# A recommender tower: weight loads interleaved with table loads, dense sets moved one step, and last sets of 64, 32, 32 samples regrouped as 96 and 32

### What is the reference?

```python
e = stack([tbl_f[ids[:, f]] for f in range(32)], axis=1)     # 512 x 32 x 256
dots = einsum('bnd,bmd->bnm', e, e)
z = dots[:, iu, ju]                                          # pairs i < j, 496 of them
h = concatenate([z, dense_ctx], axis=1)                      # 512 x 512
h = maximum(h @ W_top1 + b_top1, 0.0)                        # 512 x 512
h = maximum(h @ W_top2 + b_top2, 0.0)                        # 512 x 256
y = h @ W_top3                                               # 256 x 1
```

### What does the change do?

The order of the loads is changed: the ids of the picked tables come one table at a time, just ahead of their table, and the weights of layer 1 go out in pairs of blocks between the later table loads. The second and third dense sets have each step one unit sooner. The copies of the dots of spreads 3 to 5 stand in one unit instead of two. The last sets are 96 samples, done in portions like the large ones but in the second bank, and 32 in strips. The waits now count by the style of the sets. The last of the new set's four clips on ScalarE stands behind the copies of the last unit's dots.

```diff
-BATCHES = [(0, 8), (8, 8), (16, 8), (24, 4), (28, 2), (30, 2)]
-DENSE_SETS = 3
+BATCHES = [(0, 8), (8, 8), (16, 8), (24, 6), (30, 2)]
+STYLE = ["dense", "dense", "dense", "dense", "quad"]
+HOME = [0, 0, 0, 0, 3]
 PLACE = {}
-for n_ in range(6):
+for n_ in range(7):
     PLACE.setdefault(4 * n_ + 4, []).append((n_, 0))
-    PLACE.setdefault(4 * n_ + 5, []).append((n_, 1))
-PLACE[28] = [(6, 0), (6, 1)]
+    PLACE.setdefault(4 * n_ + (5 if n_ < 3 else 4), []).append((n_, 1))
 PLACE[30] = [(7, 0), (7, 1)]
-PIECES = {8 * b_ + 10 + n_: (b_, n_) for b_ in range(DENSE_SETS) for n_ in range(6)}
+PIECES = {8 * b_ + (10 if b_ == 0 else 9) + n_: (b_, n_) for b_ in range(3) for n_ in range(6)}
...
+def until(b, **each):
+    return sum(each.get(style, 0) for style in STYLE[:b])
...
                     sp.wait_ge(low_done, f - RAW + 1)
+                sp.dma_start(picked_sb[:, f, :],
+                             picked_ids[f, :].partition_broadcast(P)).then_inc(picked_here[f], 16)
                 sp.dma_start(raw[:, f % RAW, :, :], picked_tables[f]).then_inc(raw_here[f % RAW], 16)
...
-            sp.dma_start(picked_sb[:, 0, :], picked_ids[0, :].partition_broadcast(P)).then_inc(picked_here, 16)
             load_table(0)
...
-            sp.dma_start(picked_sb[:, 1:, :], picked_ids[1:, :].partition_broadcast(P)).then_inc(picked_rest_here, 16)
-            for f in range(1, RAW):
-                load_table(f)
-            for j in range(JO):
-                sp.dma_start(w1[:, j, :], w1_in[:, j, :]).then_inc(w1_here, 16)
-            sp.dma_start(w2[:, :, :], w2_in).then_inc(w2_here, 16)
+            load_table(1)
...
             for i in range(0, SINGLE_ROWS, AT_ONCE):
-                if i % (2 * AT_ONCE) == 0 and i // (2 * AT_ONCE) + RAW < len(PICKED):
-                    load_table(i // (2 * AT_ONCE) + RAW)
+                n = i // AT_ONCE
+                if n % 2 == 0 and n // 2 + RAW < len(PICKED):
+                    load_table(n // 2 + RAW)
+                if n < JO // 2:
+                    for j in (2 * n, 2 * n + 1):
+                        sp.dma_start(w1[:, j, :], w1_in[:, j, :]).then_inc(w1_here, 16)
+                if n == JO // 2:
+                    sp.dma_start(w2[:, :, :], w2_in).then_inc(w2_here, 16)
...
-                if u == 29:
-                    take_part(3)
-            clip_h2(2)
-            clip_h1(3)
-            take_y(2)
+            clip_piece(3, 0)
             place_dots(8, 0)
             place_dots(8, 1)
-            clip_h2(3)
-            take_y(3)
-            take_part(4)
+            clip_piece(3, 1)
+            clip_piece(3, 2)
             take_embT(UNITS - 1)
-            clip_h1(4)
             place_dots(9, 0)
             place_dots(9, 1)
+            clip_piece(3, 3)
+            take_part(4)
+            clip_h2(3)
+            clip_h1(4)
+            take_y(3)
             clip_h2(4)
-            take_part(5)
             take_y(4)
-            clip_h1(5)
-            clip_h2(5)
-            take_y(5)
...
-                if u == 29:
-                    layer1_strips(3)
-                if u == 30:
-                    gather_strips(3)
-                    layer3(2)
+            layer1_piece(3, 0)
             u = UNITS - 1
             transposes(u, (0,))
             gram(u - 1)
+            layer1_piece(3, 1)
+            transposes(u, (1,))
+            layer1_piece(3, 2)
+            transposes(u, (2,))
+            layer1_piece(3, 3)
+            gram(u)
             layer2(3)
-            transposes(u, (1,))
+            layer1_strips(4)
             layer3(3)
-            layer1_strips(4)
-            transposes(u, (2,))
             gather_strips(4)
-            gram(u)
             layer2(4)
-            layer1_strips(5)
             layer3(4)
-            gather_strips(5)
-            layer2(5)
-            layer3(5)
```

More of the change, by code:

```diff
@@ L134, in build_program @@
         rows_ready = sem("rows_ready")
-        picked_here = sem("picked_here")
-        picked_rest_here = sem("picked_rest_here")
+        picked_here = [sem(f"picked_here{n}") for n in range(len(PICKED))]
         slot_row_here = sem("slot_row_here")
@@ L171, in banks @@
         def banks(b):
-            if b < DENSE_SETS:
-                return [mlp_ps[0], mlp_ps[0]]
-            return [mlp_ps[1], mlp_ps[1]] if b == DENSE_SETS else own[b - DENSE_SETS - 1]
+            return [[mlp_ps[0]] * 2, [mlp_ps[1]] * 2, own[0], own[1]][HOME[b]]
         def part_ps(b, h):
-            at = HIDDEN1 // 2 * h if b == DENSE_SETS else 0
+            at = HIDDEN1 // 2 * h if STYLE[b] == "pair" else 0
             return banks(b)[h][:, at:at + HIDDEN1 // 2]
@@ L182, in h1_ps @@
             n = UNIT * BATCHES[b][1]
-            at = n * (m if b <= DENSE_SETS else m % 2)
+            at = n * (m % 2 if STYLE[b] == "quad" else m)
             return banks(b)[m // 2][:, at:at + n]
@@ L187, in h2_ps @@
             n = UNIT * BATCHES[b][1]
-            at = n * m if b <= DENSE_SETS else 0
+            at = 0 if STYLE[b] == "quad" else n * m
             return banks(b)[m][:, at:at + n]
@@ L309, in take_part @@
             def take_part(b):
-                if b == DENSE_SETS:
-                    act.wait_ge(part_done, 1)
-                    act.activation(part_sb[:, :], mlp_ps[1][:, :], ACT.Copy).then_inc(part_act, 1)
+                if STYLE[b] == "pair":
+                    act.wait_ge(part_done, until(b, pair=1, quad=2) + 1)
+                    act.activation(part_sb[:, :], banks(b)[0][:, :], ACT.Copy).then_inc(part_act, 1)
                 else:
-                    act.wait_ge(part_done, 2 * (b - DENSE_SETS))
+                    act.wait_ge(part_done, until(b, pair=1, quad=2) + 1)
                     act.activation(part_sb[:, 0:HIDDEN1 // 2], part_ps(b, 0), ACT.Copy).then_inc(part_act, 1)
@@ L321, in clip_piece @@
             def clip_piece(b, m):
-                act.wait_ge(h1_done, M1 * b + m + 1)
+                act.wait_ge(h1_done, until(b, dense=4, pair=1, quad=2) + m + 1)
                 clip(b, m).then_inc(h1_act, 1)
             def clip_h1(b):
-                act.wait_ge(h1_done, M1 * DENSE_SETS + (1 if b == DENSE_SETS else 2 * (b - DENSE_SETS)))
-                for m in range(M1 if b == DENSE_SETS else 2):
+                act.wait_ge(h1_done, until(b, dense=4, pair=1, quad=2) + 1)
+                for m in range(M1 if STYLE[b] == "pair" else 2):
                     last = clip(b, m)
@@ L332, in clip_h2 @@
                 n = UNIT * BATCHES[b][1]
-                act.wait_ge(h2_done, b + 1 if b <= DENSE_SETS else 2 * b - DENSE_SETS)
-                for m in range(M2 if b <= DENSE_SETS else 1):
+                act.wait_ge(h2_done, until(b, dense=1, pair=1, quad=2) + 1)
+                for m in range(1 if STYLE[b] == "quad" else M2):
                     last = act.activation(h2T[:, m, 0:n], h2_ps(b, m), ACT.Relu, bias=b2[:, m:m + 1])
@@ L359, in _ @@
                     take_pick(f, c)
-                if u in PIECES and u < UNITS - 2:
+                if u in PIECES:
                     b, n = PIECES[u]
@@ L438, in one_hots @@
             def one_hots(f):
-                dve.wait_ge(picked_here if f == 0 else picked_rest_here, 16)
+                dve.wait_ge(picked_here[f], 16)
                 if f >= SPLIT:
@@ L456, in take_part @@
             def take_part(b):
-                dve.wait_ge(part_done, 2 * (b - DENSE_SETS) + 1)
+                dve.wait_ge(part_done, until(b, pair=1, quad=2) + 2)
                 dve.tensor_copy(part_sb[:, HIDDEN1 // 2:], part_ps(b, 1)).then_inc(part_dve, 1)
             def clip_h1(b):
-                dve.wait_ge(h1_done, M1 * DENSE_SETS + 2 * (b - DENSE_SETS) + 1)
+                dve.wait_ge(h1_done, until(b, dense=4, pair=1, quad=2) + 2)
                 for m in (2, 3):
@@ L468, in clip_h2 @@
                 n = UNIT * BATCHES[b][1]
-                dve.wait_ge(h2_done, 2 * b - DENSE_SETS + 1)
+                dve.wait_ge(h2_done, until(b, dense=1, pair=1, quad=2) + 2)
                 dve.tensor_scalar(h2T[:, 1, 0:n], h2_ps(b, 1), b2[:, 1:2], 0.0,
@@ L549, in dots_here @@
                 pe.wait_ge(dots_act, k)
-                if b > DENSE_SETS:
-                    pe.wait_ge(embT_dve, UNITS - 2 + b - DENSE_SETS)
-                    pe.wait_ge(embT_act, UNITS - 2 + b - DENSE_SETS)
+                if HOME[b] == 1:
+                    pe.wait_ge(pick_act, CHUNKS * len(PICKED))
+                if HOME[b] >= 2:
+                    pe.wait_ge(embT_dve, UNITS - 3 + HOME[b])
+                    pe.wait_ge(embT_act, UNITS - 3 + HOME[b])
+                before = [x + 1 for x in range(b) if HOME[x] == HOME[b]]
+                if before:
+                    pe.wait_ge(y_ready, before[-1])
             def layer1_piece(b, m):
@@ L557, in layer1_piece @@
                     dots_here(b)
-                    if b >= 1:
-                        pe.wait_ge(y_ready, b)
                 else:
-                    pe.wait_ge(h1_act, M1 * b + m)
```

(26 more changed lines are left out.)

### What does the profiler show before the change?

The page is one execution under the profiler, slowest core; times in us unless marked ns, Lnnn a source line. Parts: engine busy times, 40 slices in busy tenths (PEclk is TensorE's granted clock), DMA queues, the critical chain, the costliest instruction groups (busy, mean ns, idle before and its releaser), DMA issues.

```text
span 169.3 us, 7059 instructions
## 1 busy us (share of the span) xinstructions
PE 141.1 (83%) x2944; PEld 125.3 (74%) x2944; DVE 89.6 (53%) x245; ACT 73.6 (43%) x180; POOL 107.0 (63%) x116
## 2 busy tenths in 40 slices
PE   0041969429988998999999999999958999999995
PEld 0031969329988988999999988999736998387874
DVE  2197677242999799673881166373362135053531
ACT  0043062062976297434832274362551244286441
POOL 2777777777777777777777777777777777000000
PEclk9999999956999999999999999999995799999998
DMA  3969999987836667683434333334333333100000
GB/s 33 257 223 337 377 378 396 400 295 200 288 102 233 219 186 283 163 307 103 121 104 108 116 98 113 112 103 119 100 104 116 94 111 113 31 6 4 4 0 0
DMA packets 9123, 27.34 MB, mean 162 GB/s; under 512 B 2818, under 2 KB 3203, under 8 KB 8068
## 3 DMA queue, kind: packets, MB, share of 16 engines
q0 software_dynamic: 5328, 14.56, 28.3%
q1 hardware_dynamic: 3332, 12.33, 20.9%
q10 hardware_dynamic: 432, 0.00, 0.1%
HBM read 26.88 MB, written 0.00 MB: 159 GB/s over the span
## 4 chain that ended last, share of the span: by engine, by line
POOL 55%; PE 23%; issue 18%; DMA 3%; DVE 0%; ACT 0%; ACTq 0%
POOL emb L271 55%; PE mlp_ps L563 6%; PE gram_ps L527 3%; PE embT_ps L510 3%; PE mlp_ps L613 2%; PE embT_ps L613 2%; PE embT_ps L584 2%; PE mlp_ps L576 2%; DMA emb<-in_tables,rows 2%; DMA ids_sb<-in_ids 1%; PE embT_ps L599 1%; PE mlp_ps L625 1%; PE mlp_ps L599 0%; ACT h2T L335 0%; DVE rows L395 0%
## 5 line engine op out<-in xcount | busy, mean ns | idle before, releaser
L271 POOL DMA_INDIRECT emb<-in_tables,rows x111 | 106.5, 960 | 35.5 <-issue 33.2
L541 PE MATMUL mlp_ps<-onehot,high 128*128 128x256 f32 x128 | 35.8, 313 | 11.8 <-ACT pickedT L220 6.6
L510 PE MATMUL embT_ps<-ident,emb 128*128 128x128 f32 x222 | 33.6, 290 | 13.4 <-DMA emb<-in_tables,rows 13.4
L214 DVE COPY embT<-embT_ps 128x512 f32<-128x512 f32 (+1 forms) x32 | 20.0, 624 | 44.8 <-PE embT_ps L510 44.6
L510 PEld LDWEIGHTS embT_ps<-ident,emb 128*128 128x128 f32 x222 | 26.9, 150 | 15.7 <-issue 11.9
L541 PEld LDWEIGHTS mlp_ps<-onehot,high 128*128 128x128 f32 x128 | 26.5, 207 | 13.1 <-ACT pickedT L220 7.1
L541 PE MATMUL mlp_ps<-onehot,low 128*128 128x256 f32 x128 | 34.0, 299 | 0.0
L527 PEld LDWEIGHTS gram_ps<-embT 128*32 128x32 f32 x2048 | 23.4, 111 | 7.2 <-issue 5.9
L527 PE MATMUL gram_ps<-embT 128*32 128x32 f32 x2048 | 28.2, 201 | 0.6 <-issue 0.4
L541 PEld LDWEIGHTS mlp_ps<-onehot,low 128*128 128x128 f32 x128 | 26.6, 208 | 0.0
L563 PE MATMUL mlp_ps<-dots,w 128*128 128x128 f32 x192 | 25.9, 292 | 0.0
(11 more groups left out here) (39 smaller groups left out, 48.2 us busy)
## 6 DMA issues: line engine op xcount, KB each, us to landing
raw<-in_tables SPq DMA_DIRECT2D x8, 1024.0 KB, 7.4
w<-in_w SPq DMA_DIRECT2D x8, 256.0 KB
emb_single<-in_tables SPq DMA_DIRECT2D x128, 1.0 KB
emb<-in_tables,rows POOLq DMA_INDIRECT x111, 3.5
picked_sb<-in_picked_ids SPq DMA_DIRECT2D x1, 896.0 KB, 6.3
w<-in_w SPq DMA_DIRECT2D x1, 512.0 KB, 13.5
picked_sb<-in_picked_ids SPq DMA_DIRECT2D x1, 128.0 KB, 6.1
ids_sb<-in_ids SPq DMA_DIRECT2D x1, 68.0 KB, 2.1
```

What stands on the lines that cost most here:

```text
L214: return copy(dst, src, *args)
L271: pool.indirect_dma_start(emb[:, u % RING, g, :], None, tables, bass.IndirectOffsetOnAxis(rows[:, g, u:u + 1], 0),).then_inc(emb_here[u % ...
L510: last = pe.transpose(embT_ps[u % 2][c][:, g, :], src[:, P * c:P * (c + 1)], ident[:, :])
L541: last = pe.matmul(pick_ps(), part[:, f % SPLIT, s, P * c:P * (c + 1)], onehot[:, f % SPLIT, s, :], start=(s == 0 and n == 0), stop=(s == ...
```

### What were the times without the change?

| What | Value |
|---|---|
| Median of three runs | 171.29 us |
| Profiled execution: its time, its span | 171.06 us, 169.3 us |
| Busy in the span | TensorE 141.1 us, GpSimd 107.0, VectorE 89.6, ScalarE 73.6 |
| Shares of the chain that ended last | GpSimd 55%, TensorE 23%, issue 18%, DMA 3% |
| TensorE busy in 32 to 36 us, and granted clock there and in 36 to 40 us | 0.00 us; 0.82, 0.50 |
| TensorE busy in 118 to 121, 121 to 124 and 124 to 128 us | 3.00, 2.14, 2.34 us |
| Granted clock in 121 to 124, 124 to 128, 128 to 132, 132 to 136 and 136 to 140 us | 1.00, 0.84, 0.50, 0.81, 1.00 |
| Last two starts of a gather on GpSimd | 141.37 and 142.62 us |
| Start of the transposes of units 29 and 30 | 140.00 and 147.24 us |

### What did the forecast say?

Bound: GpSimd's gathers up to unit 26, then TensorE to the end. Unit 30 near 143.4 us plus 20.4 us gave 163.8 us, then the same 5.6 us, so the 3.8 us gained went back: 171.2 us, range 169.7 to 172.6.

### Did it help?

Run time went up by 2.1%.

The changed kernel takes 175.35 us (median of four runs, 173.19 to 176.66) against 171.24 us before: a ratio of 1.0206, interval 1.0108 to 1.0303. It is slower, by 1.1 to 3.0%.

A forecast was written before the change was run, and what follows sets the result against it.

The forecast's parts named there:

- no clear change: Whole kernel: 171.2 us predicted against 171.24 before; chances faster 0.40, within 0.2% 0.26, slower 0.34.
- That unit 30 would start sooner because the strips of 64 samples leave unit 29: TensorE, unit 29: strips of 3.65 us leave, so unit 30's transposes start near 143.4 us instead of 147.24.
- That the tail would give back what was won, through two waits behind the copies of the dots: TensorE, after the grams of units 29 and 31: waits on copies help give back the 3.8 us gained.
- That the whole tail costs 26.0 us, 20.4 to the last gathering of strips and 5.6 from there to the end: From unit 30's transposes: 20.4 us to the last gathering of strips, at 163.8 us, then the same 5.6 us.
- That the clock would fall at unit 25, as it did at unit 26 before: TensorE, one unit sooner than before: low clock expected again; the portion there before cost 3.71 us at half clock.
- this case: Strongest other side: clock stays full through unit 25, unit 30 follows its gathers from 142.5 us; 170.2 us, no separate chance.
- That the early loads can fill the hole in TensorE's work at 32 to 36 us: TensorE, early: transfers brought forward can fill this hole; given nothing, as TensorE catches up with the gathers by 121 us anyway.

### Why was the prediction wrong?

The forecast was 171.2 us with no clear change; measured were 175.35. The main cause of the loss is the new tail: the set of 96 samples makes TensorE stand still for 1.9 and 2.0 us, waiting for copies of the dots (the products of all pairs of rows) and, the second time, for a clip behind them (ScalarE's step that adds the bias to a portion of layer 1 and cuts it off at zero). Behind these holes its clock can fall to half, which cost another 3.0 us in the profiled execution. With the fourth clip moved ahead of the copies, and the gram of unit 30 and the first transposes of unit 31 moved into the first hole, the loads and all else as changed, the kernel took 169.14 us, 0.9935 of the kernel before (170.55 us beside it).

All profiled executions side by side. The tail runs from the start of the transposes of unit 30, the last but one of the 32 units of 16 samples, to the end of the span:

| Kernel | Unit 30 starts, us | Span, us | Tail, us | Half clock in the tail |
|---|---|---|---|---|
| before | 147.24 | 169.3 | 22.1 | no |
| changed | 144.65 | 173.7 | 29.1 | twice |
| changed, both holes filled with spare matmuls | 143.12 | 169.4 | 26.3 | no |
| changed, fourth clip moved ahead of the copies | 143.94 | 168.1 | 24.2 | no |
| changed, clip and gram moved | 142.90 | 166.7 | 23.8 | no |
| changed, old order of loads | 142.81 | 170.7 | 27.9 | once |
| changed, old last sets | 146.99 | 169.2 | 22.2 | once, in strips |

- **That unit 30 would start sooner because the strips of 64 samples leave unit 29: right in kind, 1.2 us short.** Forecast near 143.4 us, measured 144.65; with the old last sets put back it was 146.99 again. The forecast let TensorE wait for no gather behind those of unit 26; but it waited until 138.23 us for the last gather of unit 28, which took 4.21 us to land (the awaited one of unit 26 before took 2.76), and worked without a pause from there to unit 30. The gathers were also late: the last one starts at 144.00 us instead of 142.62, mostly because 12 of 111 took over 1 us each, against 6 before. With the old order of loads the last gather starts at 142.55 us; with the new one it varied from 142.27 to 144.00 us between kernels. The loads may cost up to 1.4 us in an execution; that they do was not shown, and with the old loads the kernel still took 174.05 us, 1.0245 of the kernel before.
- **That the tail would give back what was won, through two waits behind the copies of the dots: right in kind, and the waits were named (forecast 1.5 to 2.0 us each, measured 1.91 and 2.02).** What it left out of the first one is ScalarE's copy of the third set's result, which ends that wait: its 0.32 us run behind ScalarE's copies of the dots, and TensorE waits for it since the set of 96 takes the same bank.
- **That the whole tail costs 26.0 us, 20.4 to the last gathering of strips and 5.6 from there to the end: this is the step that failed.** It was priced at full clock throughout, and no rival had the clock fall there. Measured were 29.05 us (173.7 - 144.65). The rows at half clock make up 3.0 us of that: transposes 0.63 - 0.38, gram 1.08 - 0.76, one portion 2.85 - 2.02, layer 2 2.37 - 2.02, strips 3.21 - 1.93. With spare matmuls in both holes, the waits untouched, the tail took 26.3 us (169.4 - 143.12), close to the forecast sum, and the kernel 171.79 us, 1.0082 of the kernel before. In the profiled execution the miss is thus the clock (3.0 us) and unit 30's later start (1.2 us).
- **That the clock would fall at unit 25, as it did at unit 26 before (granted clock 0.50 in 128 to 132 us): wrong.** The granted clock is 1.00 in every window of 4 us from 100 to 148 us of the changed kernel. TensorE was busier there, 3.68 and 3.22 us in 120 to 124 and 124 to 128 us, against 3.13 and 2.34 before. The forecast had 170.2 us for this case; it brought little, since TensorE waited for a gather again until 138.23 us and the tail was longer.
- **That the early loads can fill the hole in TensorE's work at 32 to 36 us, which was given no weight: not borne out, and it did not matter.** TensorE still stood still for 3.45 us up to 37.17 us (5.30 us up to 36.82 before), and a new hole of 2.37 us ended at 59.47 us. Layer 3 of the first set starts at 98.29 us, against 97.50, and 40 us later TensorE still waited for gathers.

On the clock, the Trainium skill's page "TensorE: Matmul & The Clock Gate", section "Part 1: The HAM clock gate", says that the gate knows two levels only, half and full. The windows here agree: 0.50 and 1.00, and values between only in the microsecond in which it changes. The same page, section "HAM oscillation — how this bites in real kernels", tells of a kernel that goes back to half clock in each wait for DMA data, some 3 to 5 us long, between short bursts of matmuls. The runs here show the same behind shorter waits, 1.9 and 2.0 us in the changed kernel, though not behind each of them, and show that the wait need not be for a DMA.

### What carries over to other kernels?

A hole of 2 us in TensorE's work near the end of a kernel should be priced as the hole plus a possible stretch at half clock behind it; for the two holes here that was 3.9 us of idle time and 3.0 us of clock. Before a set of work is regrouped, look in each helper engine's fixed list for the step that TensorE waits for and what stands ahead of it: here one clip moved ahead of two copies, and nothing else, won 3.3 us. If a hole cannot be closed, work that waits for nothing can be put into it: here even useless matmuls won 2.1 us through the clock.

### What did the runs show of the hardware that was not expected?

- Spare matmuls made a kernel faster: 14 extra matmuls, 3.6 us of TensorE time put into two waits, brought the ratio to the kernel before from 1.0206 to 1.0082.
- The fall of the clock is not a function of the length of one hole. A hole of 1.91 us ahead of the first portion was followed by half clock in the changed kernel, and by none in the kernels with the clip moved or with the old loads. With the old last sets half clock followed waits of 0.66 and 0.38 us. What decides it stays open.
- The number of gathers over 1 us on GpSimd varied between kernels with the same loads: 12, 11, 9, 8 and 10 of 111. With the old order of loads it was 6 and 5. What lengthens one was not tried.
